# Layernorm feeding gated linear attention and a channel-mixing FFN: token group 0 is normalised in token tiles and transposed on TensorE, runs in an order of its own on each engine, and the clip of the denominator is folded into the division

### Which function is being tuned?

```python
xn  = layernorm(x)                                # over 512 channels, x is (8, 2048, 512)
q, k, v = split(xn @ Wqkv.T + bqkv)               # 16 heads of 32
q = elu(q * scale) + 1;  k = elu(k * scale) + 1
denom = clip(sum_d(q * cumsum_t(k)), 1e-3, None)  # per head
y = q * cumsum_t(k * v) / denom
attn = y @ Wproj.T + bproj
x_prev = xn shifted by one token
xr = mu_r * xn + (1 - mu_r) * x_prev;  xk = mu_k * xn + (1 - mu_k) * x_prev
ffn = sigmoid(xr @ W_r.T) * (relu(xk @ W_k.T)**2 @ W_v.T)
out = x + attn + ffn
```

### What was edited?

In group 0 each tile of 128 tokens gets its statistics, its inverse deviation (GpSimd) and its normalisation (VectorE) by itself, token-major, and TensorE transposes the normalised tile into four PSUM banks; the channel-major load of group 0 is left out. ScalarE rounds the high parts out of these banks, VectorE makes the low parts and copies the values to xn. The products of zeros are replaced by five products of the rounded first token tile with itself and two more after each tile. Group 0 has its own written-out order on GpSimd, ScalarE and VectorE; 21 weight blocks in place of 13 get their low parts from GpSimd, 7 in place of 15 from VectorE. For groups 1 to 3 the orders stay. In all groups the clip of the denominator is dropped as an operation, and min(1/denominator, 1000) is taken in the last multiplication. The channel-major input is laid out in another order. Cut to its core (ScalarE's order shown in part):

```diff
-WARM_UP = 14
-WARM_KEEP = 4
+RAMP = 5
+KEEP = 2
...
-W_LO_POOL = [0, 1, 2, 3, 16, 17, 18, 19, 20, 21, 22, 23, 24]
+W_LO_POOL = [0, 1, 2, 3, 4, 5, 8, 9, 10, 11, 12, 13, 14, 15, 16, 17, 19, 21, 23, 25, 27]
...
+        def x_T(c):
+
+            return psum[:, FIRST + c]
+
+        def shift_bank(g, kind, c):
+
+            return x_T(c) if g == 0 and kind == VEC_MU_K else spare
...
             load_tokens(0)
-            load_xt(0, 0)
+            sp.dma_start(vecs[:], vectors).then_inc(vec_loaded, 16)
             load_weights(0)
             load_weights(1)
-            load_xt(0, 1)
...
+            def tile_inverse(t):
+                pool.wait_ge(tile_var, t + 1)
+                pool.tensor_tensor(rstd_col[:, t:t + 1], rstd_col[:, t:t + 1], minus_half[:, 0:1], ALU.pow).then_inc(tile_rstd, 1)
...
-            row_rstd(0)
-            w_low(0)
-            w_low(1)
-            for c in range(CB):
-                xs_low(0, c)
-                if c < 2:
-                    w_low(2 + c)
+            for t in range(TILES):
+                tile_inverse(t)
+            for n in range(6):
+                w_low(n)
             for c in range(CB):
                 xk_low(0, c)
-
-            for g in range(GROUPS):
+            w_low(8)
+            w_low(9)
+            times_q(0, 0)
+            w_low(10)
+            w_low(11)
+            times_q(0, 1)
+            w_low(12)
+            ka_low(0, 0)
+            w_low(13)
+            ka_low(0, 1)
+            w_low(14)
+            ka_low(0, 2)
+            w_low(15)
+            ka_low(0, 3)
+            w_low(16)
+            xr_low(0, 0)
+            xr_low(0, 1)
+            row_rstd(1)
+            xr_low(0, 2)
+            xr_low(0, 3)
+            w_low(17)
+            times_q(0, 2)
+            w_low(19)
+            edge(1)
+            w_low(21)
+            y_low(0, 0)
+            times_q(0, 3)
+            w_low(23)
+            y_low(0, 1)
+            w_low(25)
+            y_low(0, 2)
+            w_low(27)
+            y_low(0, 3)
+            add_x(0, 0)
+            for c in range(CB):
+                xs_low(1, c)
+            add_x(0, 1)
+            xk_low(1, 0)
+            xk_low(1, 1)
+            add_x(0, 2)
+            xk_low(1, 2)
+            xk_low(1, 3)
+            add_x(0, 3)
...
-                if c == 0 and g > 0:
+                if g == 0:
+                    act.wait_ge(tile_T, TILES)
+                    round_hi(hi[:, c], x_T(c)).then_inc(xs_hi_done, 1)
+                    return
...
-            act.dma_start(vecs[:], vectors).then_inc(vec_loaded, 16)
-            xs_high(0, 0)
-            w_high(0)
-            w_high(1)
-            w_high(2)
-            w_high(3)
-            xs_high(0, 1)
-            xs_high(0, 2)
-            xs_high(0, 3)
-            act.wait_ge(vec_ready, 1)
+            act.wait_ge(tok_loaded[0], 16)
+            round_hi(ka_hi[:, 0], res[:, 0]).then_inc(ramp_ready, 1)
+            for n in range(FIRST):
+                w_high(n)
             for c in range(CB):
-                xk_before(0, c)
+                xs_high(0, c)
...
+            half_relu(0, 0)
+            w_high(18)
+            ka_high(0, 0)
+            half_relu(0, 1)
+            w_high(19)
+            ka_high(0, 1)
+            half_relu(0, 2)
+            w_high(20)
+            half_relu(0, 3)
+            ka_high(0, 2)
+            xr_before(0, 0)
+            w_high(21)
+            ka_high(0, 3)
+            xr_before(0, 1)
+            xr_high(0, 0)
+            xr_before(0, 2)
+            xr_high(0, 1)
...
+            def tile_stats(g, t):
+                dve.wait_ge(tok_loaded[t], 16 * (g + 1))
+                dve.bn_stats(stats[:, t], res[:, t]).then_inc(stats_done, 1)
+
+            def aggregate(g, t):
+                dve.wait_ge(stats_done, TILES * g + t + 1)
+                to = mean_rstd[:, 0:2 * TILES].rearrange("p (s t) -> p t s", t=TILES)[:, t]
+                return dve.bn_aggr(to, stats[:, t])
+
+            def tile_epsilon(t):
+                dve.wait_ge(tile_mean, t + 1)
+                dve.tensor_scalar(rstd_col[:, t:t + 1], rstd_col[:, t:t + 1], LN_EPS, None, ALU.add).then_inc(tile_var, 1)
+
+            def tile_normalise(t):
+                dve.wait_ge(tile_rstd, t + 1)
+                if t == 0:
+                    dve.wait_ge(ramp_ready, 1)
+                dve.tensor_scalar(res[:, t], res[:, t], mean_rstd[:, t:t + 1], mean_rstd[:, TILES + t:TILES + t + 1],
+                                  ALU.subtract, ALU.mult).then_inc(tile_norm, 1)
+
+            def x_copy(c):
+                dve.wait_ge(xs_hi_done, c + 1)
+                dve.tensor_copy(body(c), x_T(c)).then_inc(xn_done, 1)
+
+            def x_low(c):
+                hi, lo = s_pair(0)
+                dve.wait_ge(xs_hi_done, c + 1)
+                dve.tensor_tensor(lo[:, c], x_T(c), hi[:, c].bitcast(F32), ALU.subtract).then_inc(xs_lo_done, 1)
...
-                dve.tensor_scalar(den[:], den[:], DENOM_EPS, None, ALU.max).then_inc(clip_done, 1)
-                dve.wait_ge(clip_done, i + 1)
...
-                dve.tensor_tensor(kv(e), kv(e), kk(e), ALU.mult).then_inc(y_done, 1)
+                dve.scalar_tensor_tensor(kv(e), kk(e), 1.0 / DENOM_EPS, kv(e), ALU.min, ALU.mult).then_inc(y_done, 1)
...
+            dve.wait_ge(consts_ready, 1)
+            for t in range(TILES):
+                tile_stats(0, t)
+                aggregate(0, t).then_inc(tile_mean, 1)
+                tile_epsilon(t)
+                if t > 1:
+                    tile_normalise(t - 2)
+            tile_normalise(TILES - 2)
+            tile_normalise(TILES - 1)
+            for c in range(CB):
+                x_low(c)
+                x_copy(c)
+            w_low(6)
+            w_low(7)
+            k_whole(0, 0)
+            running_sums(0, 0)
+            q_whole(0, 0)
+            k_whole(0, 1)
+            running_sums(0, 1)
+            q_whole(0, 1)
+            ka_whole(0, 0)
+            divide(0, 0)
+            ka_whole(0, 1)
+            ka_whole(0, 2)
+            row_stats(1, 0)
+            row_stats(1, 1)
+            ka_whole(0, 3)
+            token_shift(0, 0, xr_prev, VEC_MU_R, xr_done)
+            row_stats(1, 2)
+            token_shift(0, 1, xr_prev, VEC_MU_R, xr_done)
+            row_stats(1, 3)
+            token_shift(0, 2, xr_prev, VEC_MU_R, xr_done)
+            row_variance(1)
+            k_whole(0, 2)
+            token_shift(0, 3, xr_prev, VEC_MU_R, xr_done)
+            running_sums(0, 2)
+            q_whole(0, 2)
+            stats_transpose(1)
+            divide(0, 1)
+            w_low(18)
+            k_whole(0, 3)
+            running_sums(0, 3)
+            q_whole(0, 3)
+            divide(0, 2)
+            w_low(20)
+            mix(0, 0)
+            for c in range(CB):
+                centre(1, c)
+            w_low(22)
+            divide(0, 3)
+            mix(0, 1)
+            w_low(24)
+            for c in range(CB):
+                normalise(1, c)
+            w_low(26)
+            mix(0, 2)
+            mix(0, 3)
+            for c in range(CB):
+                token_shift(1, c, xk_prev, VEC_MU_K, xk_done)
+            for e in range(CB):
+                finish(0, e)
...
-                if before >= 0:
+                if before < 0:
+                    pe.wait_ge(xk_done, job - FIRST + 1)
...
-            pe.wait_ge(zeros_ready, 1)
-            for _ in range(WARM_UP):
-                pe.matmul(psum[:, FIRST], ka_hi[:, 0, 0:P], ka_hi[:, 0], start=True, stop=True)
             pe.wait_ge(ident_ready, 1)
-            for s, made, to_rows in ((0, mean_done, mean_mm), (1, rstd_done, rstd_mm)):
-                pe.wait_ge(made, 1)
-                for t in range(TILES):
-                    column = mean_rstd[:, s * TILES + t:s * TILES + t + 1]
-                    last = pe.transpose(psum[:, RING - s, t * P:(t + 1) * P], column.broadcast_to([P, P]), ident[:])
-                last.then_inc(to_rows, 1)
-            for _ in range(WARM_KEEP):
-                pe.matmul(psum[:, FIRST], ka_hi[:, 0, 0:P], ka_hi[:, 0], start=True, stop=True)
-
+            def ramp(count):
+                for _ in range(count):
+                    pe.matmul(psum[:, 0], ka_hi[:, 0, 0:P], ka_hi[:, 0], start=True, stop=True)
+
+            pe.wait_ge(ramp_ready, 1)
+            ramp(RAMP)
+            for t in range(TILES):
+                pe.wait_ge(tile_norm, t + 1)
+                for c in range(CB):
+                    last = pe.transpose(x_T(c)[:, t * P:(t + 1) * P], res[:, t, c * P:(c + 1) * P], ident[:])
+                last.then_inc(tile_T, 1)
+                ramp(KEEP)
```

More of the change, by code:

```diff
@@ L486, in _ @@
-            w_high(8)
-            w_high(9)
-            for g in range(GROUPS):
+            act.wait_ge(tok_loaded[0], 16)
+            round_hi(ka_hi[:, 0], res[:, 0]).then_inc(ramp_ready, 1)
+            for n in range(FIRST):
+                w_high(n)
+            for c in range(CB):
```

(78 more changed lines are left out.)

159 lines of the change are left out of this document (41 added, 118 removed).

### What does the profiler show before the change?

The page is one execution under the profiler, slowest core; times in us unless marked ns, Lnnn a source line. Parts: engine busy times, 40 slices in busy tenths (PEclk is TensorE's granted clock), DMA queues, the critical chain, the costliest instruction groups (busy, mean ns, idle before and its releaser), DMA issues.

```text
span 340.1 us, 3911 instructions; the slowest of 8 cores (338.3 to 340.1 us)
## 1 busy us (share of the span) xinstructions
PE 323.8 (95%) x1382; PEld 263.0 (77%) x1382; DVE 217.3 (64%) x330; ACT 159.9 (47%) x259; POOL 192.6 (57%) x175
## 2 busy tenths in 40 slices
PE   6899998689979999999999999999999999999996
PEld 4578886468756888888888888888888888888886
DVE  3669999665962569577852569578742567677112
ACT  1449907981271443963470443963550445852000
POOL 1487437998659136874387037874486028844510
PEclk9569999989998999999999999999999999999999
DMA  7899303203002402304002402203002300000002
GB/s 182 286 324 330 114 1 125 62 3 123 0 2 93 139 18 78 109 0 125 1 0 101 147 0 96 91 1 123 2 16 107 126 0 0 0 3 0 0 32 94
DMA packets 12500, 25.97 MB, mean 76 GB/s; under 512 B 1216, under 2 KB 1472, under 8 KB 12480
## 3 DMA queue, kind: packets, MB, share of 16 engines
q1 hardware_dynamic: 12336, 25.71, 23.2%
q10 hardware_dynamic: 144, 0.01, 0.0%
HBM read 21.51 MB, written 4.21 MB: 76 GB/s over the span
## 4 chain that ended last, share of the span: by engine, by line
PE 67%; DVE 13%; POOL 9%; DMA 5%; ACT 2%; issue 2%; SPq 1%; DVEq 0%; POOLq 0%
PE psum L808 22%; PE psum L810 22%; PE psum L809 22%; DMA xn<-x_t 5%; DVE w_lo L635 3%; POOL pair_lo L248 3%; POOL w_lo L248 2%; POOL ka_lo L248 2%; DVE y_raw L658 1%; ACT psum L404 1%; DVE pair_raw L631 1%; DVE xn L611 1%; DVE xn L621 1%; POOL y_lo L248 1%; POOL res L302 1%
## 5 line engine op out<-in xcount | busy, mean ns | idle before, releaser
L808 PE MATMUL psum<-pair_hi,w_hi 128*128 128x512 f32 x304 | 119.4, 393 | 5.9 <-POOL pair_lo L248 4.8
L809 PE MATMUL psum<-pair_lo,w_hi 128*128 128x512 f32 x304 | 118.8, 391 | 0.0
L810 PE MATMUL psum<-pair_hi,w_lo 128*128 128x512 f32 x304 | 118.8, 391 | 0.0
L808 PEld LDWEIGHTS psum<-pair_hi,w_hi 128*128 128x128 f32 x304 | 57.2, 188 | 20.5 <-issue 5.3
L810 PEld LDWEIGHTS psum<-pair_hi,w_lo 128*128 128x128 f32 x304 | 57.3, 189 | 12.1
L809 PEld LDWEIGHTS psum<-pair_lo,w_hi 128*128 128x128 f32 x304 | 57.4, 189 | 11.5
L248 POOL TENSOR_TENSOR pair_lo<-pair_raw,pair_hi 128x512 fp32r<-128x512 f32 x32 | 42.3, 1337 | 14.6 <-ACT pair_hi L384 14.2
L446 ACT ACTIVATE ex<-psum,vecs 128x512 f32<-128x512 f32 x32 | 24.8, 774 | 52.2 <-PE psum L810 52.2
L658 DVE TENSOR_TENSOR_SCAN y_raw<-ones,carry,psum 128x512 f32<-128x512 f32 x32 | 39.2, 1268 | 0.6
L292 POOL TENSOR_TENSOR y_raw<-y_raw,qq 128x512 f32<-128x512 f32 x16 | 21.1, 1318 | 27.0 <-DVE qq L665 26.4
L289 POOL COPY carry<-y_raw 128x2 f32<-128x2 f32 x16 | 4.0, 253 | 50.8 <-DVE y_raw L658 50.8
(11 more groups left out here) (75 smaller groups left out, 498.1 us busy)
## 6 DMA issues: line engine op xcount, KB each, us to landing
res<-x_tok SPq DMA_DIRECT2D x16, 256.0 KB, 3.7
xn<-x_t SPq DMA_DIRECT2D x8, 512.0 KB, 5.6
res<-x_t SPq DMA_DIRECT2D x4, 1024.0 KB, 5.6
out_t<-res SPq DMA_DIRECT2D x15, 256.0 KB, 2.0
w_raw<-weights SPq DMA_DIRECT2D x3, 1024.0 KB, 16.2
w_raw<-weights SPq DMA_DIRECT2D x2, 1536.0 KB, 21.6
rows<-stat_rows SPq DMA_DIRECT2D x3, 512.0 KB, 3.9
w_raw<-weights SPq DMA_DIRECT2D x2, 512.0 KB, 9.5
```

The lines of the kernel that those rows point to most:

```text
L808: pe.matmul(to, w_hi[:, n, c], hi[:, c], start=(c == 0), stop=False)
L809: pe.matmul(to, w_hi[:, n, c], lo[:, c], start=False, stop=False)
L810: return pe.matmul(to, w_lo[:, n, c], hi[:, c], start=False, stop=(c == CB - 1))
```

### What were the times without the change?

| what | us |
|---|---|
| median of 3 runs | 343.03 (342.49 to 343.06) |
| the profiled execution, its own time | 342.08 |
| its span on the slowest core (all cores 338.3 to 340.1) | 340.1 |
| TensorE matmuls busy | 323.8 (95%) |
| VectorE busy | 217.3 (64%) |
| GpSimd busy | 192.6 (57%) |
| ScalarE busy | 159.9 (47%) |

### Did it help?

Faster: a run takes 5.0% less time than it did.

The kernel after took 326.12 us (median of 4 runs, 324.82 to 329.89), the kernel before 342.78 us (median of 4 runs, 342.49 to 343.06): a ratio of 0.9502, with a 95% interval of 0.9459 to 0.9544. The ratio leaves out the slow run of 329.89 us, in which one core took 328.1 us and the others at most 323.1 us. The profiled execution of the kernel after took 324.82 us; its slowest core had a span of 322.9 us, the others 321.2 to 322.5 us, and all but one core had a mean granted clock of 1.000 (0.999 that one), where the kernel before had 0.969 to 0.985.

What follows compares the result with a forecast made beforehand. TensorE was taken to bound the kernel almost everywhere, at about 0.225 us a pass; 343.0 - 4.5 (start) - 7.5 (waits and low clock in group 0) = 331.0 us, with a range of 326.5 to 337.5 us.

Steps and rivals of the forecast that it cites:

- the folded clip: Division in all groups: the folded clip, together with groups 1 to 3, was to give about nothing.
- that term: Later in group 0: about 7.5 us of TensorE waits and low clock were to come back, with some remaining.
- The strongest way to the other side: Group 0: GpSimd late with weights or xr, and low-clock transposes delaying the first pass 3 us; about 346 us, slower 0.06.
- Taking weight blocks off VectorE: Group 0: eight weight blocks move to GpSimd, about 10 us of its work; one reason for the 7.5 us back.
- The start: Start of group 0: first pass at about 13.5 us, then hardly a gap; about 4.5 us of the 4.9 us lost back.
- The other way that the prediction feared: Start of group 0: transposes run at the low clock and delay the first pass by 3 us; part of the 346 us case.
- The clock at the start: Start of group 0: TensorE busy with hardly a gap from the first tile on, so most of 4.9 us comes back.

### Why the time fell by more than predicted

**The main cause was named rightly.** What brought most of the gain is the new order of work in the first token group, on VectorE, ScalarE and GpSimd, which has every operand ready before TensorE wants it. The prediction put most of the gain on the waits of TensorE in that group and the low clock behind them, and the experiments agree. With the old orders and the old split of the weight blocks put back into the kernel after, it took 347.95 us where the kernel after took 337.50 us on the same chip: 10.5 us. With the new orders and split alone, the kernel before went from 352.18 to 341.05 us: 11.1 us of the 14.7 us that the whole change brought there. The new start, with the folded clip, is worth the other 3.6 to 4.2 us.

**The step that failed is the size of that term.** The prediction said that about 7.5 us of waits and low clock would come back in the first group and some would remain. On the chip of the timing 13.7 us came back and nothing remained: after its first real pass TensorE waited for nothing, the granted clock stayed at 1.00, and the passes from the 49th to the last took 293.8 us, where the kernel before took 307.5 us. The 7.5 us are exactly the sum of the two largest waits that the profile lists, 4.8 us for low parts from GpSimd and 2.7 us for the mixing. The low clock was named and got no size, and three things were left out. Another listed wait, for the low part of a weight block, was 1.1 us. Thirteen passes behind the waits started every 0.43 us in place of every 0.23 us, which cost 2.7 us. And stopping and starting again, in gaps too short to be listed, cost some 2.4 us. The whole could have been had beforehand: from the 49th pass to the last there are 1,307 distances between starts, at the prediction's own 0.225 us 294.1 us, and the kernel before took 307.5 us for them, which leaves 13.4 us.

**The missed range is small because two errors partly cancel.** The first group gave 6.2 us more than was forecast and the start 1.1 us less (on the two profiled cores). Neither the 331.0 us nor the closeness of 326.12 us to the range says that the sizes were right.

**GpSimd did not become the bottleneck, though its list grew.** The strongest way to the other side was that its longer list would come late. It was nearly full, as predicted: busy 28.1 us between 30 and 60 us, where it had been busy 16.1 us before. Yet it was in time, because what it needs came earlier. In the kernel before it idled 13.9 of those 30 us, waiting for VectorE or for ScalarE, which waited for VectorE in turn; then it had low parts of y and of weights ahead of xr, the token-shifted operand that TensorE wanted. (The prediction saw an attention low part between those of xr. It stood ahead of them; between them stood a weight block.) The new orders have the high parts of xr ready at 51.9 us in place of 69.8 us, and the low parts at 57.4 us in place of 71.9 us. TensorE reached the first job that reads xr at 63.6 us before, so no reordering of GpSimd alone could have spared it the whole wait. Which of the three engines' orders counts for how much was not separated.

**Taking weight blocks off VectorE was not needed.** With the old split in the new order the kernel took 339.54 us beside 337.50 us, with overlapping ranges, 0.9 us less on the die with the steadier clock, and no wait of TensorE. The prediction had listed this move among the reasons. Nor do the added blocks matter as a filling for GpSimd, which was busy for only 20.8 of the 30 us in that kernel. It is the order of the group's usual work that counts. What the new split would do in the old order is not known.

**The start: right in mechanism, too large in size.** The prediction had 4.5 us, from a first pass at 13.5 us and the full pace behind it. The full pace came (48 passes in 11.0 us in place of 15.7 us on the profiled cores), but the first pass was at 15.20 us on the slowest core and at 14.1 us in the median. On the slowest core the weights landed at 12.10 us and were rounded at 14.51 us, and the last transposes ended at 14.52 us; only then could ScalarE round the tokens. The prediction had no term for the landing of the weights. The gain was 3.4 us. The other way that the prediction feared, transposes at the low clock, did happen on this core: its last four took 1.03 us, where those of core 0 took 0.60 us. They cost little, as the weights came no earlier. On five other cores the transposes came last, by 0.1 to 0.8 us; without the extra products ahead of them the weights came last on seven cores of eight, and the first pass stayed at 13.5 to 15.1 us.

**The clock at the start.** The prediction expected a busy TensorE to keep it up. Of two kernels on one chip, the one with the products of the token tile ran its 48 interleaved passes in 11.3 to 12.1 us on seven cores of eight; without them four cores took 13.3 to 14.7 us. So they help some cores by about 2 us, and the time of the kernel hardly: 345.35 us with them and the clip back, 344.30 us without them. In the kernel before passes start every 0.43 us from 101.2 us on, soon after TensorE had stood still for 2.26 us, and every 0.23 us from 104.6 us on. The Trainium skill, "TensorE: Matmul & The Clock Gate", says in its section on what is actually happening that the array runs at 1.2 GHz until it has been busy, and at 2.4 GHz afterwards. The trace agrees, with these two distances.

**Rightly left out: the folded clip.** With the clip put back as an operation of its own, TensorE waited for nothing after its first pass, and on the die with the steadier clock the gain over before was 14.8 us. VectorE has slack there. On the other die the gain was only 9.2 us, but a kernel with the folded clip and without the extra products at the start gained hardly more there, 10.4 us. The kernel after itself was not run on that chip, so this part is less firmly shown than the rest.

**A hole closed alone brought nearly nothing.** Moving the second mixing alone in the kernel before took its wait away and brought 0.4 us (354.17 against 354.60 us), not the 4 us that its wait and the low clock behind it suggest. The trace of the kernel before, on the chip of the timing, points to the reason: two of its cores waited only 0.3 us for this mixing and were no faster from the 49th pass to the last (307.3 and 307.5 us) than the profiled core with its 2.3 us (307.5 us), as they lost as much elsewhere, in part by a longer stretch at the low clock (granted clock 0.52 between 66 and 76 us, against 0.83). The move itself was tried only on a chip with a reduced clock.

### What carries over to other kernels?

Where one engine bounds a kernel, take the time from its first to its last instruction, subtract the number of instructions times their pace, and find by the starts of the same instruction in each stage where the rest was lost. This gives what can be won, while the listed waits give only a part: 8.6 of 13.7 us here. A helper engine with much idle time can still be the one that is late: look at what stands in its list ahead of the operand wanted, at when it idled before, and at who kept it waiting then. Look at several cores before a hole on one is given a price: here the wait for the mixing was 0.3 us on two cores and 2.3 us on the profiled one, with the same time in the end. A first group that carries extra work deserves an order of its own; here 10.5 to 11.1 us of 352 were in that.

### What did the runs show of the hardware?

The same kernel took 326.12 us on one chip and 337.50 us on another, and the kernel before 342.78, 352.18 and 354.60 us on three. The difference goes with the granted clock. This is core 4 of the kernel after on the second experimental chip, in two of its windows, with TensorE busy throughout in both; the third number from the end is the granted clock, 0.83 and 1.00:

```profile
50.00:60.00 10.00, 10.00 (x40) 8.31 (x40) 8.75 (x14) 8.36 (x14) 9.86 (x10) 0.83 0.31 108
75.00:90.00 15.00, 15.00 (x67) 12.42 (x67) 11.09 (x18) 7.85 (x14) 13.16 (x10) 1.00 0.00 1
```

Windows of two microseconds (52 to 54, 54 to 56, 56 to 58 us) show 0.81. The Trainium skill, "TensorE: Matmul & The Clock Gate", section "Seeing it yourself", describes a peak-current limiter that takes a die to 13/16 (0.81) of the clock under dense matmuls on several of its cores, holds it while the load lasts, and says to budget for that in all-core kernels. The two experimental chips agree with the level, but not with its lasting: core 4 was back at 1.00 from 61.2 to 124.6 us with TensorE busy throughout, and had 0.972 in the mean. The chip of the timing shows none of it: there eight cores ran dense passes for 300 us at 1.00. The whole change was worth 14.7 us on the second experimental chip against 16.7 us on the chip of the timing. That slower passes hide part of the waits would fit this, but no run separates it from other differences between the chips.

A second thing: the granted clock in the profile does not show every low stretch. In the kernel without the products of the token tile, core 0 started passes at half the pace from 14.41 us on (four in 2.08 us), while its windows gave a granted clock of 1.00:

```profile
14.00:16.00 2.00, 1.59 (x4) 1.31 (x5) 1.61 (x3) 1.82 (x4) 2.00 (x2) 1.00 1.03 382
16.00:18.00 2.00, 2.00 (x7) 1.54 (x6) 2.00 (x5) 1.47 (x3) 0.91 (x2) 1.00 1.07 396
```

Seven passes in 2 us are not the nine or more of the full pace. The first entry of the clock on that core stands at 20.48 us, and a stretch without an entry is shown as 1.00. The distance between starts is the safer measure.
